# Graph attention and routed experts: two context bursts a unit with a fifth weights pair, block 2's routing and row loads moved ahead, slot results in two PSUM banks

## The edit

Each unit's context products are issued in two bursts of 32 matmuls, behind step 4 and behind step 0 of the next unit, instead of four of 16 behind steps 0, 2, 4 and 6; a ring of five weights pairs holds the exponentials, and each pair is released by itself. The adjacency loads of blocks 1 to 3 for the key side move from the SyncE queue to GpSimd's, with one buffer. Block 2's turn, gates, choice, ranks and scatter move ahead of back(3), block 3's turn, gates and ranks into the first expert slots. The hidden values of the dense layer are laid out so that the first layer of expert 2 can be loaded ahead of the second, and the first two row loads stand between the two. Five slots, not four, are placed from the first three blocks alone. The table of the later slots is computed in two parts, the second one in slot 1, and from slot 3 on second_half alternates between PSUM banks 4 and 5.

```diff
-        EARLY = 4
+        EARLY = 5
+        TURN_BANK = (2, 2, 2, 4)
+        RING = 5
+        def weight_pair(n, j):
+            slot = (8 * n + j) % RING
+            if slot < 4:
+                return weights[:, slot, :, :]
+            return (fifth_late if n >= N - H else fifth_pair)[:, :, :]
+        def y_bank(j):
+            return 4 if j < 3 else 4 + j % 2
...
 # SyncE
-                    if n and n + 1 + H < N:
-                        sp.wait_ge(maskB_next, n + H)
-                        load_adjB(*divmod(n + 1 + H, H))
...
-                sp.wait_ge(down_done, 2 * 4)
-                load_expert_set(sp, 2)
-                store_x1(3)
+                sp.wait_ge(down_done, 2 * 4 - 1)
+                load_expert_layer(sp, 2, 0, experts_in)
                 for j in range(2):
                     load_rows(j)
+                sp.wait_ge(down_done, 2 * 4)
+                load_expert_layer(sp, 2, 1, last_in)
+                store_x1(3)
...
 # GpSimd
+                def next_adjB(b, h):
+                    pool.wait_ge(maskB_next, H * b + h)
+                    pool.dma_start(adjB[:, 0, :, :], adjT_t[:, 2 * h:2 * h + 2, b * TB:(b + 1) * TB])\
+                        .then_inc(adjB_later, 16)
...
-                scatter(0)
+                scatter(0, range(0, 3))
+                gap_power(1)
+                scatter(0, (3,))
                 row_factors(1, 2)
-                gap_power(1)
-                scatter(1)
+                scatter(1, range(0, 3))
                 gap_power(2)
-                scatter(2, range(0, 2))
+                scatter(1, (3,))
+                scatter(2)
                 row_factors(1, 3)
-                scatter(2, range(2, TPB))
                 gap_power(3)
                 scatter(3)
...
 # VectorE
+                choose_first(1)
+                choose_second(1)
                 ffn_sum(2, 1)
                 new_x(2, (2, 3))
+                new_stats(2, (2, 3))
+                new_moments(2)
+                send(1)
+                for f in range(5):
                     split_hidden(3, f)
                 choose_first(2)
                 choose_second(2)
+                for f in range(5, FC):
+                    split_hidden(3, f)
+                send(2)
+                early_table()
                 ffn_sum(3, 0)
...
+                choose_first(3)
+                choose_second(3)
+                low_hidden(0)
+                low_rows(2)
                 send(3)
-                low_rows(2)
-                low_hidden(0)
-                final_table()
+                ends_of_groups()
...
+                    if j == 1:
+                        final_table()
...
 # ScalarE
-                        act.wait_ge(context_added, 4 * n + j // 2 + 1)
-                        act.activation(weights[:, j % 4, :, :], ps[:, 2 + 2 * (j % 2):4 + 2 * (j % 2), :],
+                        at_least(act, context_added, 8 * n + j + 1 - RING)
+                        act.activation(weight_pair(n, j), ps[:, 2 + 2 * (j % 2):4 + 2 * (j % 2), :],
...
 # TensorE, add_context
-                    pe.wait_ge(weights_ready, 8 * n + 2 * g + 3)
-                    for j in (2 * g, 2 * g + 1):
+                    pe.wait_ge(weights_ready, 8 * n + 4 * g + 5)
+                    for j in range(4 * g, 4 * g + 4):
...
-                    mm.then_inc(context_added, 1)
+                        mm.then_inc(context_added, 1)
...
 # TensorE, the loop of units
                         if j == 0 and n:
-                            add_context(n - 1, (n - 1) % H, 3)
-                        elif j and j % 2 == 0:
-                            add_context(n, h, j // 2 - 1)
+                            add_context(n - 1, (n - 1) % H, 1)
+                        elif j == 4:
+                            add_context(n, h, 0)
...
 # TensorE, block 3 and the slots
                     hidden(3, f)
-                    if f == 6:
+                    if f == 0:
                         ranks(1)
-                turn_xn(2)
+                    elif f == 3:
+                        turn_xn(2)
+                    elif f == 4:
+                        gates(2)
+                ranks(2)
                 for a in range(TPB):
                     back(3, a)
-                    if a == 0:
-                        gates(2)
-                    elif a == 2:
-                        ranks(2)
-                turn_xn(3)
-                gates(3)
...
                         if j == 0 and m == HC // 2:
+                            turn_xn(3)
+                        elif j == 1 and m == HC - 2:
                             ranks(3)
...
                 first_half(0, this)
+                gates(3)
+                pe.wait_ge(last_in, 16)
...
-                    pe.wait_ge(y_ready, 1 + tiles_to(j))
+                    pe.wait_ge(y_ready, 1 + tiles_to(j if j < 3 else j - 1))
```

More of the change, by code:

```diff
@@ L236, in graph_attention_and_experts @@
         adjB_in = [sem(f"adjB_in{i}") for i in range(2)]
+        adjB_later = sem("adjB_later")
         qs = at("qs", [KR + 2, 4, TB], F32R, M_QS)
@@ L242, in graph_attention_and_experts @@
         weights = at("weights", [P, 4, 2, TB], F32, M_WEIGHTS)
+        fifth_pair = at("fifth_pair", [P, 2, TB], F32, M_ADJB + 4 * KB)
+        fifth_late = at("fifth_late", [P, 2, TB], F32, M_MASKB + 9 * KB)
+        RING = 5
[4 more added lines that the diff above has]
+            return (fifth_late if n >= N - H else fifth_pair)[:, :, :]
         masked = at("masked", [P, 2, T], F32, M_MASKED)
@@ L264, in graph_attention_and_experts @@
         gT = [wall[:, 1 + q, :, :, :].rearrange("p n k c -> p (n k c)")
-              .rearrange("p (w f t) -> p w f t", w=2, f=FC) for q in range(2)]
+              .rearrange("p (a w f t) -> p a w f t", a=TPB, w=2, f=FC) for q in range(2)]
         cT = at("cT", [P, 2, DC, TB], F32, M_ADJB)
@@ L281, in graph_attention_and_experts @@
         xb = at("xb", [P, 2, TPB, D], F32, M_WCH + 8704)
-        b2b = at("b2b", [P, E, D], F32, M_ADJA)
+        b2b = at("b2b", [P, E, D], F32, M_ADJA + 8704)
         late = [M_WCH + 8704 + 8 * KB, M_ADJB]
@@ L289, in small @@
             return at(name, shape, dt, where)
-        past = at("past", [P, 3, LATER, 2 * E], F32, M_ADJA + 8 * KB + 4352)
+        past = at("past", [P, 3, LATER, 2 * E], F32, M_ADJA)
         tabf = small("tabf", [P, 12, LATER], F32, 1)
@@ L331, in graph_attention_and_experts @@
         assert late[0] <= M_TURN
-        xr = at("xr", [P, 2, 2, ROW], F32, M_ADJA + 8 * KB)
+        xr = at("xr", [P, 2, 2, ROW], F32, M_ADJA + 4352)
         meta = at("meta", [P, 2, 2, ROW - D], F32, M_MASKB + 4 * KB)
@@ L337, in graph_attention_and_experts @@
         g4 = ffn_w[:, 0, :, :].rearrange("p h c -> p (h c)").bitcast(F32).rearrange("p (m t) -> p m t", m=HC)
-        c_in = sem("c_in")
+        last_in = sem("last_in")
         ffn_in = sem("ffn_in")
@@ L353, in load_set, with load_expert_layer @@
                              split_weights[s, n, :, :, :, :].rearrange("p k h c -> p (k h c)")).then_inc(done, 16)
+        def load_expert_layer(sp, e, n, done):
+            sp.dma_start(wall[:, e, n, :, :].rearrange("p k c -> p (k c)"),
+                         split_weights[e + 1, n, :, :, :, :].rearrange("p k h c -> p (k h c)")).then_inc(done, 16)
         def load_expert_set(sp, e):
@@ L359, in graph_attention_and_experts @@
         ln2_in = sem("ln2_in")
-        bo_in = sem("bo_in")
+        bias_in = sem("bias_in")
         gw_in = sem("gw_in")
@@ L474, in load_adjB @@
                 def load_adjB(b, h):
-                    sp.dma_start(adjB[:, h % 2, :, :], adjT_t[:, 2 * h:2 * h + 2, bass.ds(b * TB, TB)])\
+                    sp.dma_start(adjB[:, h % 2, :, :], adjT_t[:, 2 * h:2 * h + 2, b * TB:(b + 1) * TB])\
                         .then_inc(adjB_in[h % 2], 16)
@@ L508, in load_constants @@
                     sp.dma_start(wo[:, :, :], Wo.rearrange("(c p) n -> p c n", p=P)).then_inc(wo_in, 16)
-                    sp.dma_start(bo_b[:, :], bo.partition_broadcast(P)).then_inc(bo_in, 16)
+                    sp.dma_start(bo_b[:, :], bo.partition_broadcast(P)).then_inc(bias_in, 16)
                     sp.dma_start(s2_b[:, :], ln2_scale.partition_broadcast(P)).then_inc(ln2_in, 16)
@@ L639, in _ @@
                     load_inv(n, b, h)
[L640 to L643, removed]
                     if n == N - H:
@@ L671, in _ @@
                 load_expert_set(sp, 0)
-                sp.wait_ge(context_added, 4 * N + 2)
+                sp.wait_ge(context_added, 8 * N)
                 for e in range(3, E):
@@ L675, in _ @@
                 sp.wait_ge(attn_ready, 2 * NB)
-                sp.dma_start(b1s[:, :, :], b1).then_inc(c_in, 16)
+                sp.dma_start(b1s[:, :, :], b1).then_inc(bias_in, 16)
                 def load_rows(j):
@@ L696, in _ @@
                 store_x1(2)
-                sp.wait_ge(down_done, 2 * 4)
-                load_expert_set(sp, 2)
-                store_x1(3)
```

(111 more changed lines are left out.)

4 lines of the change are left out of this document (removed).

## The program it belongs to

```python
# x (2048, 256), adj (2048, 2048), 8 heads of 32, 8 experts, top 2, all float32
hs, ht = layer_norm(_layernorm(x)), layer_norm(h_target)
q = (ht @ Wq + bq).reshape(T, H, HD) / sqrt(HD)
k = (hs @ Wk + bk).reshape(S, H, HD)
v = (hs @ Wv + bv).reshape(S, H, HD)
logits = where(adj != 0, einsum('thd,shd->hts', q, k), NEG)
attn = einsum('hts,shd->thd', softmax(logits), v).reshape(T, D) @ Wo + bo
h2 = layer_norm(ht + attn)
x = x + h2 + gelu(h2 @ W1) @ W2
xn = _layernorm(x)
top, idx = top_k(xn @ gate_w.T, 2);  w = softmax(top)
for e in range(8):
    y = gelu(xn @ w1[e].T + b1[e], exact) @ w2[e].T + b2[e]
    x = x + comb[:, e] * y          # comb holds w at idx, else 0
```

## Where the time went without the edit

| | before |
|---|---|
| median of 3 runs | 1020.83 us |
| profiled execution, own time | 1018.01 us |
| its span | 1016.3 us |
| TensorE busy, granted clock | 938.0 us (92%), 0.975 |
| ScalarE busy | 726.3 us (71%) |
| VectorE busy | 676.1 us (67%) |
| GpSimd busy | 548.1 us (54%) |
| 95 to 720 us: TensorE, ScalarE, VectorE busy | 609.50, 542.00, 481.71 us of 625 |
| 760 to 800 us: TensorE busy, granted clock | 29.59 us of 40, 0.74 |

### Its profile

One profiled execution on the slowest core, in us unless ns is written; L12 is line 12 of the kernel. 1 busy time (PEld: TensorE's weight loads), 2 busy tenths in 40 slices (PEclk: granted clock), 3 DMA queues, 4 the chain that ended last, 5 costly groups with the idle time before them and its releaser, 6 DMA issues. The chain is left out here.

```text
span 1016.3 us, 20737 instructions
## 1 busy us (share of the span) xinstructions
PE 938.0 (92%) x6686; PEld 570.2 (56%) x6750; DVE 676.1 (67%) x2002; ACT 726.3 (71%) x913; POOL 548.1 (54%) x481
## 2 busy tenths in 40 slices
PE   2797999999999999999999999989967999999995
PEld 1364444444444444444444446556655889889874
DVE  7676777888787978778877874655662734434331
ACT  4544999999999899998999995755424554554552
POOL 6647388676676767675665896400553422322321
PEclk9798999999999999999999999999986999999998
DMA  9587765753538563567267546591535232232310
GB/s 295 166 253 202 214 221 194 271 191 122 195 111 280 178 206 118 176 219 251 99 200 258 181 148 231 195 417 46 184 105 191 63 58 43 52 54 38 45 28 3
DMA packets 74122, 165.16 MB, mean 163 GB/s; under 512 B 14402, under 2 KB 42306, under 8 KB 68098
## 3 DMA queue, kind: packets, MB, share of 16 engines
q1 hardware_dynamic: 50306, 95.89, 29.0%
q0 software_dynamic: 19856, 66.75, 21.1%
q10 hardware_dynamic: 3856, 1.19, 0.5%
HBM read 118.48 MB, written 59.60 MB: 175 GB/s over the span
## 5 line engine op out<-in xcount | busy, mean ns | idle before, releaser
L1062 DVE CUSTOM_DVE_ANT_0 masked<-ps,maskA 128x512 f32<-128x512 f32 x512 | 346.1, 688 | 96.9 <-PE ps L1779 94.6
L1578 ACT ACTIVATE masked<-masked,negmax 128x2048 f32<-128x2048 f32 x128 | 256.6, 2005 | 33.5 <-DVE negmax L1068 30.7
L1779 PE MATMUL ps<-ks,qs 96*128 96x512 f32 x512 | 256.1, 534 | 14.0 <-DVE piecemax L1062 13.9
L1681 ACT ACTIVATE weights<-ps 128x1024 f32<-128x1024 f32 x256 | 248.6, 1010 | 20.0 <-PE ps L1804 19.5
L1802 PE MATMUL ps<-qs,ks 98*128 98x512 f32 x512 | 226.0, 501 | 0.8 <-DMA qs<-shift_lo 0.8
L1804 PE MATMUL ps<-maskB,identb 128*128 128x512 bf16 x448 | 176.1, 393 | 0.0
L1779 PEld LDWEIGHTS ps<-ks,qs 96*128 96x128 f32 x512 | 98.9, 193 | 97.0 <-DVE piecemax L1062 80.8
L948 POOL DMA_INDIRECT out_rows<-y,ids x39 | 60.3, 1545 | 153.3 <-DVE y L1293 129.6
L793 POOL TENSOR_SCALAR maskB<-adjB 128x1024 bf16<-128x1024 int32 x32 | 116.5, 3642 | 38.7 <-DMA adjB<-in_adjT 35.3
L1816 PE MATMUL ps<-weights,v_all 128*32 128x256 f32 x2048 | 137.0, 385 | 0.0
L1804 PEld LDWEIGHTS ps<-maskB,identb 128*128 128x128 bf16 x512 | 50.0, 98 | 127.6 <-issue 124.9
(11 more groups left out here) (230 smaller groups left out, 1154.5 us busy)
## 6 DMA issues: line engine op xcount, KB each, us to landing
expert_rows<-pad_rows POOLq DMA_DIRECT2D x73, 272.0 KB, 5.8
split_weights<-whl POOLq DMA_DIRECT2D x36, 512.0 KB, 3.4
adjA<-in_adj SPq DMA_DIRECT2D x16, 1024.0 KB, 7.7
adjB<-in_adjT SPq DMA_DIRECT2D x32, 512.0 KB, 5.7
wall<-split_weights SPq DMA_DIRECT2D x16, 1024.0 KB, 16.1
wch<-in_w1T POOLq DMA_DIRECT2D x14, 512.0 KB, 5.9
wch<-in_w2T POOLq DMA_DIRECT2D x14, 512.0 KB, 5.9
xr<-expert_rows SPq DMA_DIRECT2D x16, 272.0 KB, 2.7
```

Of the source, the lines that this page charges most:

```text
L1062: dve.tensor_tensor_reduce(masked[:, a % 2, k * 512:(k + 1) * 512], ps[:, u % 2, :], maskA[:, a, k * 512:(k + 1) * 512], 1.0, NO_EDGE, ALU ...
L1578: act.activation(masked[:, a % 2, :], masked[:, a % 2, :], ACT.Exp, bias=negmax[:, h % 2, a:a + 1], accum_out=rowsum[:, h % 4, a:a + 1]).t ...
L1681: act.activation(weights[:, j % 4, :, :], ps[:, 2 + 2 * (j % 2):4 + 2 * (j % 2), :], ACT.Exp).then_inc(weights_ready, 1)
L1779: pe.matmul(ps[:, u % 2, :], qs[0:KR, h % 4, a * P:(a + 1) * P], ks[0:KR, h, k * 512:(k + 1) * 512], start=True, stop=True)\
```

## Forecast, written ahead of the run

The prediction took attention to be bound by a loop through TensorE, VectorE and ScalarE, lengthened by merged bursts: 1020.8 + 45 in attention - 9 behind it = 1057 us, range 1008 to 1067.

## Measured

Slower: a run takes 3.7% more time than it did.

The changed kernel takes 1057.74 us (median of 4 runs, 1057.57 to 1062.67) against 1020.85 us before: a ratio of 1.0373, 95% interval 1.0341 to 1.0405, 37 us slower. Its profiled execution took 1057.57 us, with a span of 1055.8 us and a granted clock of 0.981, against 0.975 before; the clock isn't the cause.

What follows compares the result with a forecast made beforehand.

Steps and rivals of the forecast that it cites:

- a loop through three engines: In attention, TensorE, VectorE and ScalarE: 3.33 + 1.0 + 1.66 + 2.96 + about 0.07 = 9.0 us a half unit, 0.8 more.
- 1.66 us of latency: In attention's loop: VectorE's maximum and negated maximum let the row sum start 1.66 us after the piece completing a tile.
- The way to the other side: In attention: cheaper switches and earlier row sums keep the loop from binding; 12 us saved, about 1000 us; faster: 0.27.
- The switches saved: In attention, on TensorE: fewer bursts take a little off the loop's added time, leaving about 45 us over 30 units.
- Behind attention: After attention, up to the kernel's end: earlier scatters and the second result bank in the short slots take 9 us off.
- The last scatter of block 2: Before the first expert matmul: with block 2's choice ahead of the last down projection, scatters end some 11 us earlier.
- Block 3's routing inside the first slots: In the first expert slots: block 3's turn, gates, choice and final table take back about half of the scatters' gain.
- A fifth buffer on one link: In attention: the fifth weights pair lifts the weights limit, not the limit of the loop; no size given.

## Review

### Why the prediction was right, and where its reasons fell short

The prediction of 1057 us was met by 1057.74 us. The cause of the loss is the merging of the context bursts: with four bursts of 16 matmuls a unit put back and the rest of the change kept, the kernel took 1012.15 us, 45.6 us less. The prediction's points:

**The main cause, a loop through three engines, holds.** The prediction said that a long burst behind key scores 1 and 5 stands in a loop: key scores, burst, the piece that completes a tile, its maximum on VectorE, row sum and exponential on ScalarE, and the key scores that need the PSUM pair which that exponential frees. It forecast that a half unit grows from 8.24 to 9.0 us. The changed kernel shows 9.03 and 9.11 us from burst to burst. Where the loop closes in the trace, from key scores at 425.86 to key scores at 434.77, its terms are close to those summed: 4.19 us to the piece (4.33 in the sum), 1.66 to the row sum (1.66), 3.00 to the end of the exponential (2.96) and 0.06 to the key scores (0.07). Merging costs 45.6 us, against 45 in the sum. With VectorE's maxima taken over half of the columns, so that VectorE is lighter, moving each row sum behind one more exponential, which takes the burst out of the loop, brought the kernel from 1038.74 to 1005.82 us; with the burst in the loop both halves of a unit took 8.78 us. This shows the loop by itself.

**The step that fell short: VectorE was counted as 1.66 us of latency and not as a second limit.** The way to the other side was priced so: should the loop never bind, the kernel takes about 1000 us. With the row sums moved, and thus the loop taken away, it still took 1045.31 us, 17.5 us a unit against 18.15 in the changed kernel and 16.45 with four bursts. With VectorE's maxima over half of the columns as well, it fell to 1005.82 us. The two halves of a unit differ in this: with the row sums moved, the half in which VectorE also adds the halves of the context takes 9.10 us and the other 8.36, and with lighter maxima on top 8.46 and 7.77. In the changed kernel the trace puts the former down to VectorE (9.11 us) and only the other to the loop (9.03). VectorE reads the pieces from two PSUM banks. During a long burst it runs out of pieces, and behind it the maxima of 0.69 us each, with the two additions of 0.43 us in their midst, hold up the pieces and all that TensorE has queued behind them. That the banks are the reason is read from the chain of waits; another number of banks was not tried, nor were the additions taken out. The two limits are 0.7 us a unit apart, so the right sum was in part luck: the higher one happened to be the one summed.

**The switches saved were rightly held small.** A burst of 32 takes 1.93 us against twice 1.07 us, 0.2 us a half unit. The Trainium skill, Perfetto Trace Analysis, section Matmul Optimizations, advises to run matmuls back to back in batches, because the engine scales its power with its use. By that rule the merged bursts should have helped, and here they did not: the granted clock is 1.00 between 250 and 450 us in the kernel before, with four bursts and with two, so there was no level to win.

**Behind attention the prediction took 9 us off; 6.6 to 7.8 came, with its terms sized otherwise.** With four bursts and the rest of the change the kernel is 0.9935 of the one before, 6.6 us; by the medians it is 7.8. The last scatter of block 2 was to come some 11 us earlier against the last down projection; it came 9.8 us earlier and landed in 3.00 us instead of 2.44, and the first expert matmul is 8.8 us earlier. Block 3's routing inside the first slots was to take back about half of that: up to the last first-layer matmul the slots take 222.5 us instead of 221.2, so 1.3 us went there. Behind it the last slot is 1.0 us shorter (6.0 us to the last matmul instead of 7.0).

**A warning in the wait list.** TensorE's largest wait in attention is put down to VectorE (37.4 us against 9.5 for ScalarE), yet without the ScalarE loop the kernel won 12.4 us, and the wait for VectorE stayed at 38.1 us; where two limits bind, the sum of waits by engine tells neither what each is worth nor which binds. The Trainium skill, Perfetto Trace Analysis, section Optimization Strategies, says that when TensorE idles, the engines that block the critical path are to be sped up. The runs bear this out, but with two such limits one remedy at a time gives little: lighter maxima on VectorE alone gave 19.0 us, the row sums moved alone 12.4 us, both 51.9 us. Of that, 12.4 us are what lighter maxima give with four bursts as well.

### What to carry to other kernels

Before merging the short bursts of one engine into long ones, find the loops that pass through it and other engines, and put the burst where no loop's return is waited for; the busy share doesn't show such a loop, but the starts of three or four instructions sum it up. Then ask for the second limit: here a consumer with two buffers ran dry during a long burst and had to catch up behind it. A fifth buffer on one link (the weights pairs) did not help while the bound lay elsewhere: with four bursts a unit took 16.45 us with five pairs and 16.41 with four.

### What the runs showed of the hardware that was not expected

Moving a pair of small VectorE operations (0.43 us each, the adding of the context's halves) from behind a unit's piece 5 to behind its piece 1, where they wait for the burst, cost 54.5 us (1112.2 against 1057.7 us). The shift rows then reached TensorE late, with 21 waits of 26.6 us in all, and behind such waits TensorE ran at the lower of its two levels, 1.2 instead of 2.4 GHz: the granted clock between 250 and 450 us was 0.92 instead of 1.00, and a burst of 32 took up to 2.6 us instead of 1.93. And with four bursts, where TensorE's list of waits has only 7.2 us for VectorE's maxima in all, taking those maxima over half of the columns still won 12.4 us, 0.3 us a unit: more was won than the list holds as a wait. Where the rest comes from is not shown.
